# Count matrices by plain scatters of multiplicities, spread one-hots on ScalarE

**Trace summary.** The page is one execution under the profiler, slowest core; times in us unless marked ns, Lnnn a source line. Parts: engine busy times, 40 slices in busy tenths (PEclk is TensorE's granted clock), DMA queues, the critical chain, the costliest instruction groups (busy, mean ns, idle before and its releaser), DMA issues. The chain is left out here.

```text
span 6213.4 us, 117344 instructions
## 1 busy us (share of the span) xinstructions
PE 4829.3 (78%) x25939; PEld 3069.7 (49%) x26234; DVE 2363.3 (38%) x7290; ACT 898.4 (14%) x2431; POOL 3672.7 (59%) x3615
## 2 busy tenths in 40 slices
PE   1402478888588887788885888868888779999999
PEld 0201344445344444444443445434445458888888
DVE  5843844545433334333334333343333442000003
ACT  1610000000200002000002000020000133222222
POOL 2888866777577775777766777757777424000006
PEclk9995589999699997899997999979999889999999
DMA  6263266666466665566655666656666542111114
GB/s 232 0 74 11 9 176 184 182 179 181 145 194 185 187 194 163 177 194 188 193 162 179 189 189 187 192 153 190 192 184 188 165 148 93 49 61 52 59 35 124
DMA packets 461802, 907.26 MB, mean 146 GB/s; under 512 B 157442, under 2 KB 284191, under 8 KB 449135
## 3 DMA queue, kind: packets, MB, share of 16 engines
q0 software_dynamic: 250192, 627.20, 37.2%
q1 hardware_dynamic: 157630, 147.03, 7.6%
q10 hardware_dynamic: 53856, 131.73, 6.2%
HBM read 779.74 MB, written 125.94 MB: 146 GB/s over the span
## 5 line engine op out<-in xcount | busy, mean ns | idle before, releaser
L1060 POOL DMA_INDIRECT sets<-rows,index x2960 | 2801.6, 946 | 1065.7 <-issue 910.3
L1516 PE MATMUL bank<-sets,row_out 128*128 x3206 | 1254.5, 423 | 441.6 <-SPq L1012 341.0
L1565 PE MATMUL bank<-resid,arena 128*128 128x512 bf16 x3700 | 1249.0, 380 | 0.0
L1517 PE MATMUL bank<-sets,row_out 128*128 x3280 | 979.0, 298 | 137.0 <-SPq L1012 112.8
L1567 PE MATMUL bank<-sets,arena 128*128 128x256 bf16 x3920 | 1069.9, 273 | 13.1 <-issue 2.4
L1243 DVE TENSOR_SCALAR row_out<-arena,neg_base 128x128 bf16 x2640 | 723.5, 339 | 608.1 <-issue 408.5
L1516 PEld LDWEIGHTS bank<-sets,row_out 128*128 x3280 | 345.1, 105 | 1016.5 <-issue 779.6
L376 POOL DMA_INDIRECT dense<-one,sets x320 | 541.6, 1692 | 198.4 <-issue 96.7
L2045 PE MATMUL bank<-sets,arena 128*128 128x256 f32 x2480 | 640.0, 385 | 3.9 <-DVEq L2150 3.7
L1565 PEld LDWEIGHTS bank<-resid,arena 128*128 128x128 bf16 x3920 | 384.2, 98 | 521.4 <-issue 107.9
L1089 ACT ACTIVATE index<-arena x740 | 152.2, 206 | 3238.6 <-PE bank L1517 2062.7
(11 more groups left out here) (333 smaller groups left out, 4477.8 us busy)
## 6 DMA issues: line engine op xcount, KB each, us to landing
arena<-dense ACTq DMA_DIRECT2D x80, 1184.0 KB, 5.9
sets<-rows,index POOLq DMA_INDIRECT x2960
arena<-dense ACTq DMA_DIRECT2D x81, 384.0 KB
rows<-resid SPq DMA_DIRECT2D x56, 512.0 KB, 3.0
expert_out<-arena SPq DMA_DIRECT2D x109, 256.0 KB, 2.2
dense<-feat_t SPq DMA_DIRECT2D x16, 1568.2 KB, 46.0
rows<-sets SPq DMA_DIRECT2D x56, 256.0 KB, 3.4
arena<-expert_in SPq DMA_DIRECT2D x54, 256.0 KB, 2.7
```

The costliest lines, as they stand in the source:

```text
L1060: pool.indirect_dma_start(got0_words[:, j, 0:W0 // 2] if first else got[:, j, :], None, rows0 if first else rows, bass.IndirectOffsetOnAxi ...
L1516: pe.matmul(to, ones, rows_here[:, ds(from_here + j * wide, 2 * D)], start=start, stop=False)
L1517: mm = pe.matmul(to[:, D:2 * D], ones, rows_here[:, ds(from_here + (j * wide + 2 * D), D)], start=False, stop=stop)
L1565: pe.matmul(bank[:, 5, 0:2 * D], dense_in_sb[:, u * P:(u + 1) * P], high_parts[:, u, :], start=u == 0, stop=False)
```

**Starting point.**

| | us |
|---|---|
| time, median of 3 (lowest to highest) | 6209.21 (6206.09 to 6219.92) |
| profiled execution, its own time | 6215.78 |
| span of the profile | 6213.4 |
| PE busy | 4829.3 (78%) |
| GpSimd (POOL) busy | 3672.7 (59%) |
| VectorE (DVE) busy | 2363.3 (38%) |
| ScalarE (ACT) busy | 898.4 (14%) |
| the 320 scatters of `dense`, busy | 541.6 |

**Reference program.**

```python
x = x + gnn(layernorm(x), stack([src, dst]), edge_attr_4, ...)
x = x + ffn(layernorm(x), ...)

# gnn
deg = segment_sum(ones(E), col, n)
norm = dinv[row] * dinv[col]            # dinv = deg ** -0.5
for l in range(5):
    edge_fea = concatenate([edge_attr[:, 3:] @ ew1[l], edge_attr[:, 0:3] @ ew2[l]], -1)
    msg = norm[:, None] * (h[row] + edge_fea)
    agg = segment_sum(msg, col, n)
    h = relu(concatenate([h, agg], 1) @ mlp_w[l] + mlp_b[l])
    h = batchnorm(h)                     # and relu, but in the last layer
```

**Modification.** Each scatter now writes a value in place of adding 1: `times` holds, for each edge, one plus the number of edges with the same cell in an earlier round, in the windows of its own partition, one before and two after. The last of the rounds that write a cell so leaves the full count. To see the partition before, the windows are loaded from one window earlier. The rounds are split 7, 3 and 10 over the three blocks (before: 8, 5 and 7). In the third block the one-hots that spread the edge sums' indices, one compare on VectorE, become two activations on ScalarE, |x - lane| and then relu(1 - that).

```diff
-    ROUNDS = (8, 13, WIN)
+    ROUNDS = (7, 10, WIN)
...
+        times = sets[:, 3 * SET + 2 * NTR * WIN:3 * SET + 2 * NTR * WIN + NTR * WIN // 2].bitcast(BF16)\
+            .rearrange("p (i j) -> p i j", j=WIN)
...
+        here = slice(WIN, 2 * WIN)
+        def equal_of(j):
+            a = NTR * LAGS * j * (j - 1) // 2
+            return feat_t[:, 1, :].bitcast(BF16)[:, a:a + NTR * LAGS * j].rearrange("p (i n) -> p i n", i=NTR)
...
-                pool.indirect_dma_start(dense, bass.IndirectOffsetOnAxis(ap=scatter_at[:, i, j:j + 1], axis=0), one[:], None,
-                                        element_offset=i * ROOM, compute_op=ALU.add).then_inc(scattered[i // 4], 16)
+                pool.indirect_dma_start(dense, bass.IndirectOffsetOnAxis(ap=scatter_at[:, i, j:j + 1], axis=0), times[:, i, j:j + 1], None,
+                                        element_offset=i * ROOM).then_inc(scattered[i // 4], 16)
...
-                dve.tensor_scalar(valid, off_w[:, :, 0:WIN], 0.0, None, ALU.is_ge)
-                link(dve.scalar_tensor_tensor(valid, off_w[:, :, 0:WIN], float(P), valid, ALU.is_lt, ALU.mult))
+                link(dve.tensor_scalar(valid, off_w, 0.0, None, ALU.is_ge))
+                link(dve.scalar_tensor_tensor(valid, off_w, float(P), valid, ALU.is_lt, ALU.mult))
+                link(dve.scalar_tensor_tensor(cell, cell, trash[:], valid, ALU.subtract, ALU.mult))
+                link(dve.tensor_scalar(cell, cell, trash[:], None, ALU.add))
...
+                for j in range(1, WIN):
+                    last = dve.tensor_tensor(equal_of(j).rearrange("p i (d j) -> p i d j", j=j),
+                                             cell[:, :, :].rearrange("p i (d j) -> p i d j", j=WIN)[:, :, :, 0:j],
+                                             cell[:, :, WIN + j:WIN + j + 1].unsqueeze(3).to_broadcast([P, NTR, LAGS, j]),
+                                             ALU.is_equal)
+                link(last)
+                dve.memset(same[:, :, 0], 0.0)
+                for j in range(1, WIN):
+                    last = dve.tensor_reduce(same[:, :, j], equal_of(j), AX_X, ALU.add)
+                link(last)
+                link(dve.tensor_scalar(times, same, 1.0, None, ALU.add))
                 dve.wait_ge(clash_summed, 1)
...
-                        from_here = flat[ds(at, (P - 1) * WIN + LOOK)]
+                        from_here = flat[ds(at - WIN, (P - 1) * WIN + LOOK)]
...
+                for n in range(NTR * NL):
+                    act.wait_ge(spread_in, n + 1)
+                    if n >= 2:
+                        act.wait_ge(spread_used, n - 1)
+                    act.activation(spread[:, n % 2, :], bank[:, n % 2, :], ACT.Abs, bias=lane).then_inc(spread_far, 1)
+                    act.wait_ge(spread_far, n + 1)
+                    act.activation(spread[:, n % 2, :], spread[:, n % 2, :], ACT.Relu, bias=1.0, scale=-1.0)\
+                        .then_inc(spread_taken, 1)
...
-                def spread_rows(n):
-
-                    dve.wait_ge(spread_in, n + 1)
-                    if n >= 2:
-                        dve.wait_ge(spread_used, n - 1)
-                    dve.tensor_scalar(spread[:, n % 2, :], bank[:, n % 2, :], lane, None, ALU.is_equal)\
-                        .then_inc(spread_taken, 1)
...
                 for i in range(NTR):
-                    for n in range(NL):
-                        spread_rows(i * NL + n)
-                        if n == 1 and i:
-                            pick(i - 1)
-                pick(NTR - 1)
+                    pick(i)
```

More of the change, by code:

```diff
@@ L198, in build @@
         cell = feat_t[:, 0, NP - 2 * WS:NP - WS].rearrange("p (i j) -> p i j", j=LOOK)
-        valid = feat_t[:, 0, NP - 2 * WS - NTR * WIN:NP - 2 * WS].rearrange("p (i j) -> p i j", j=WIN)
-        assert 4 * WS <= NP and ROOM_W // 2 + 1 <= NP - 2 * WS - NTR * WIN and 3 * NTR * WIN <= 1024
+        valid = feat_t[:, 0, NP - WS:NP].rearrange("p (i j) -> p i j", j=LOOK)
+        here = slice(WIN, 2 * WIN)
+        PAIRS = NTR * LAGS * WIN * (WIN - 1) // 2
+        assert 4 * WS <= NP and ROOM_W // 2 + 1 <= NP - 2 * WS and 3 * NTR * WIN <= 1024 and PAIRS // 2 <= NP and LAGS == 4
+        def equal_of(j):
+            a = NTR * LAGS * j * (j - 1) // 2
+            return feat_t[:, 1, :].bitcast(BF16)[:, a:a + NTR * LAGS * j].rearrange("p (i n) -> p i n", i=NTR)
         trash = sb("trash", [P, 1])
-        one = sb("one", [P, 1], BF16)
         ones_col = sb("ones_col", [P, P], BF16)
@@ L391, in _ @@
                     sp.dma_start(s, d).then_inc(attr_loaded, 16)
-                sp.wait_ge(zeros_ready, 3)
+                sp.wait_ge(zeros_ready, 2)
                 for i in range(NTR):
@@ L415, in _ @@
                 pool.iota(trash[:], [[0, 1]], CELLS, 1, **imp).then_inc(consts, 1)
-                pool.memset(one[:], 1.0).then_inc(zeros_ready, 1)
                 pool.memset(ones_col[:], 1.0).then_inc(zeros_ready, 1)
@@ L484, in _ @@
                 link(dve.tensor_tensor(first_z, first_c, some, ALU.mult))
-                link(dve.tensor_scalar(starts, triples(first_z, 2), float(WIN_MAX), None, ALU.min))
+                link(dve.tensor_scalar(starts, triples(first_z, 2), float(WIN_MAX), 1.0, ALU.min, ALU.max))
                 dve.tensor_scalar(starts_i[:], starts, float(P), None, ALU.mult).then_inc(starts_ready, 1)
                 link(dve.tensor_tensor(fits[:], triples(last_c, 2), starts, ALU.subtract))
-                dve.tensor_scalar(fits[:], fits[:], float(WIN), None, ALU.is_lt)
+                link(dve.tensor_scalar(fits[:], fits[:], float(WIN), None, ALU.is_lt))
+                dve.scalar_tensor_tensor(fits[:], triples(first_z, 2), 1.0, fits[:], ALU.is_ge, ALU.mult)
                 dve.wait_ge(x_in[0], 16)
@@ L499, in _ @@
                 link(dve.scalar_tensor_tensor(cell, src_lo, float(NT * P), off_w, ALU.mult, ALU.add))
-                dve.tensor_scalar(valid, off_w[:, :, 0:WIN], 0.0, None, ALU.is_ge)
                 link(dve.scalar_tensor_tensor(cell, src_hi, float(P), cell, ALU.mult, ALU.add))
-                link(dve.scalar_tensor_tensor(valid, off_w[:, :, 0:WIN], float(P), valid, ALU.is_lt, ALU.mult))
-                link(dve.tensor_tensor(clash, cell[:, :, 0:WIN], cell[:, :, WIN:2 * WIN], ALU.is_equal))
-                link(dve.tensor_tensor(same, cell[:, :, 0:WIN], cell[:, :, 2 * WIN:3 * WIN], ALU.is_equal))
+                link(dve.tensor_scalar(valid, off_w, 0.0, None, ALU.is_ge))
+                link(dve.scalar_tensor_tensor(valid, off_w, float(P), valid, ALU.is_lt, ALU.mult))
+                link(dve.scalar_tensor_tensor(cell, cell, trash[:], valid, ALU.subtract, ALU.mult))
+                link(dve.tensor_scalar(cell, cell, trash[:], None, ALU.add))
+                link(dve.tensor_tensor(clash, cell[:, :, here], cell[:, :, 2 * WIN:3 * WIN], ALU.is_equal))
+                link(dve.tensor_tensor(same, dst_w[:, :, here], dst_w[:, :, 3 * WIN:4 * WIN], ALU.is_equal))
                 link(dve.tensor_tensor(clash, clash, same, ALU.add))
[L506 to L509, removed]
+                link(dve.tensor_tensor(clash, clash, valid[:, :, here], ALU.mult))
+                link(dve.tensor_tensor(same, dst_w[:, :, here], dst_w[:, :, WIN + 1:2 * WIN + 1], ALU.is_gt))
                 link(dve.tensor_tensor(clash, clash, same, ALU.add))
@@ L515, in _ @@
                 link(dve.tensor_tensor(light[:], light[:], fits[:], ALU.mult))
-                link(dve.tensor_tensor(valid, valid, light[:].unsqueeze(2).to_broadcast([P, NTR, WIN]), ALU.mult))
-                link(dve.scalar_tensor_tensor(same, cell[:, :, 0:WIN], trash[:], valid, ALU.subtract, ALU.mult))
+                link(dve.scalar_tensor_tensor(same, cell[:, :, here], trash[:],
+                                              light[:].unsqueeze(2).to_broadcast([P, NTR, WIN]), ALU.subtract, ALU.mult))
                 dve.tensor_scalar(scatter_at, same, trash[:], None, ALU.add).then_inc(scatter_ready, 1)
@@ L568, in _ @@
                 for i in range(NTR):
-                    at = act.value_load(starts_i[0:1, i:i + 1], min_val=0, max_val=WIN_MAX * P)
+                    at = act.value_load(starts_i[0:1, i:i + 1], min_val=P, max_val=WIN_MAX * P)
                     for flat, into in ((dst, dst_w), (src, src_w)):
-                        from_here = flat[ds(at, (P - 1) * WIN + LOOK)]
+                        from_here = flat[ds(at - WIN, (P - 1) * WIN + LOOK)]
                         act.dma_start(into[:, i, :], bass.AP(from_here.tensor, from_here.offset, [[WIN, P], [1, LOOK]],
@@ L601, in _ @@
                     turn_edges(pe, i)
-                pe.wait_ge(zeros_ready, 3)
+                pe.wait_ge(zeros_ready, 2)
                 pe.wait_ge(clash_ready, 1)
@@ L944, in build @@
         spread_taken = sem("spread_taken")
+        spread_far = sem("spread_far")
         spread_used = sem("spread_used")
@@ L1434, in _ @@
                 dve.tensor_copy(ident_b, ident[:])
```

(2 more changed lines are left out.)

**After the run.** Run time went down by 2.1%.

The changed kernel took 6085.17 us in the median (6072.75 to 6089.06, 8 runs) beside 6211.68 us (6206.09 to 6222.66, 8 runs) for the kernel before. The ratio is 0.9789, with a 95% interval of 0.9778 to 0.98. The ratio is not the plain quotient of the two medians, which would be 0.9796; the medians lie 126.5 us apart.

The account below looks back on a forecast made before the run. GpSimd's 320 serial scatters were taken to set nearly all of the three-stage preparation, up to about 766 us. Savings of 44, 76 and 6 us sum to 126 us, layers unchanged: 6083 us, range 6045 to 6130 us.

Parts of the forecast that it names:

- The price of a plain scatter: GpSimd's scatters in the preparation: 971 ns, so 1.27 us with the gap behind, in place of 1.85 us for a scatter-add.
- The rival: Scatters: 1547 ns are the price of 2-byte elements, not of the addition; about 6244 us; chance of slower 0.07.
- 320 x 0.58 = 186 us: All 320 scatters of the preparation: 0.58 us less for each would be 186 us, but the stages have other ends.
- Stage one: First part of the preparation, 7 rounds: ends near 327 us in place of 371.8, 44 us less.
- new work: VectorE ahead of the first scatter: some 35 us, 31 us of it 38 instructions, plus four more wide operations.
- Stage two: Second part of the preparation, 3 rounds: VectorE's 80 us and the stores set it, near 84 us for 160, 76 less.
- stage three: Last part of the preparation, 10 rounds for 7: 228 us of the 234 before, so 6 us less.
- the slowing: VectorE holding up GpSimd's scatters in the preparation's last part: 24 us, as in the 112 scatters before.
- the sum of 126 us: Whole preparation: savings of 44, 76 and 6 us, with few us of doubt in each; the layers' work is the same.
- ScalarE's part: Last part of the preparation: takes 58.4 us of spreads from VectorE; two passes of some 0.7 us, 80 times, under GpSimd.

**Why the prediction was right, and where it was off.**

The main cause is the price of one scatter on GpSimd, 961 ns without the addition and 1547 ns with it. By GpSimd's own account, from the kernel before to the changed one: the 320 scatters into the count matrices took 541.6 us before and 377.1 us after (164.5 us less); the first one started 30.5 us later; GpSimd waited 10.6 us more at the two meetings of all engines; from its last scatter's end to the first read of the count matrices it was 1.5 us less. 164.5 - 30.5 - 10.6 + 1.5 = 124.9 us, which is the 766.1 us less 641.2 us at which the layers start. Without the cheaper scatter the gain is gone: the changed kernel with the addition put back took 6239.2 us, 0.37% more than the kernel before, with 1547 ns for each scatter; the kernel before with the addition alone taken out took 6112.0 us beside 6218.7, with 960 ns (it has no counting work, and a repeated cell holds 1). What in the issue of an accumulating scatter takes the further 0.59 us no run here shows.

**The price of a plain scatter** was taken from another plain scatter of the kernel, 971 ns into the expert rows, though that one moves whole rows and this one 2-byte elements. It was 961 ns. The rival, that small elements were what cost 1547 ns, would have made the kernel slower; the trace of the changed kernel, with 2-byte elements at 961 ns, rules it out.

**Not all of it comes through.** The prediction did not take 320 x 0.58 = 186 us but went stage by stage, because all engines meet twice. Stage one was forecast to end near 327 us, set by VectorE with 35 us of new work; it ended at 326.4 us, but by two misses that cancel. The new work ahead of the first scatter was 30.5 us (14.1 us of compares, 13.8 us of reductions, and wider operations for all four windows), so VectorE was through at 319.2 us and not at 324; and the engines left together 7.2 us behind it, where in the kernel before they had left 3.1 us behind GpSimd's last scatter. What made that meeting longer no run shows. GpSimd, forecast to be through at 309 us, was at 316.8: its 112 scatters were slowed by 30 us and not by the 17 of before (over 100 of them took 1.16 to 1.31 us for 0.96), which VectorE's own end just hid. Stage two was forecast at 84 us, set by the row stores and VectorE's plan in place of scatters; it took 79.8 us.

**The term that was mis-sized is stage three.** The forecast was 228 us in place of 234, with the same 24 us of slowing of GpSimd by VectorE as before. Stage three took 235.0 us to the first read of `dense`, where the kernel before took 234.5 with three rounds fewer: nothing was gained. The miss is the slowing: the 160 scatters took 184.8 us, 31 us over 160 x 0.96, and the forecast had 24. Stage two, 4 us shorter than forecast, made up for a good part of it, which is why the sum of 126 us came so near; that much of it is luck.

How the slowing looks, in the changed kernel's timeline of VectorE and GpSimd for one tile of stage three:

```profile
481.47 0.96 POOL L383 DMA_INDIRECT dense<-sets  x1 [0.30 <-issue]
...
482.02 2.82 DVE L1492 TENSOR_TENSOR row_out<-arena,sets 128x2560 bf16<-128x2560 bf16 x1
...
482.73 2.94 POOL L383 DMA_INDIRECT dense<-sets  x1 [0.30 <-issue]
...
485.98 0.96 POOL L383 DMA_INDIRECT dense<-sets  x1 [0.30 <-issue]
...
486.65 1.24 DVE L1481 TENSOR_TENSOR sets<-bank,row_out 128x490 f32<-128x490 f32 x2 [0.72 <-PE bank L1723]
...
487.24 0.96 POOL L383 DMA_INDIRECT dense<-sets  x1 [0.30 <-issue]
...
487.92 1.17 DVE L1484 TENSOR_REDUCE sets<-sets 128x20 f32<-128x980 f32 x1
...
488.51 0.96 POOL L383 DMA_INDIRECT dense<-sets  x1 [0.30 <-issue]
```

The scatter that starts at 482.73 us ends at 485.67 us, 0.83 us behind the 2.82 us compare of two SBUF operands (482.02 to 484.84 us). That happens 16 times, once a tile, and 16 x some 1.95 us are the 31 us. Beside the product with one operand in PSUM (L1481) and beside the reduction (L1484) the scatter keeps its 0.96 us. The Trainium skill, SBUF — State Buffer, section "Who interferes with whom", says that a VectorE instruction with two SBUF inputs contends with a GpSimd instruction that reads SBUF, and that one with at most one SBUF input outside its two-port modes and a reduction don't: this trace agrees, with 2.94 us beside the first kind and 0.96 us beside the other two. The same section infers that a `tensor_tensor` does not stall a DMA issued by GpSimd, since building descriptors needs the write side; for these indirect scatters the 2.94 us for 0.96 say otherwise, and the measurement decides.

The slowing grew with the shorter scatter. One that is under way when the compare starts is not held: the scatter from 481.47 us keeps its 0.96 us. The next one waits out what is left of the compare. A scatter-add of 1.55 us covers more of it: in the kernel before one ran from 599.34 us, the compare from 599.53 to 602.34 us, and the next scatter-add from 601.19 us took 2.58 us, 1.03 us more than alone; after, it is 1.98 us more. The price also hangs on where in the compare the next scatter happens to start: with the spreads back on VectorE in the changed kernel the compare began just ahead of a scatter, and most of the 16 took some 3.54 us. Over all 320 the time above 1547 ns was 46.6 us before; above 0.96 us it was some 70 us after. Of the 186 us that the price alone promised, GpSimd got 164.5.

**ScalarE's part** was taken to stay under GpSimd, with two passes of some 0.7 us; they took 0.68 and 0.63 us. The prediction named no gain of its own for it. In the kernel before, the move alone let the layers begin only 5.8 us sooner (6210.7 us beside 6218.7), as the scatter-adds ended last in any case. Once the scatters are cheap it is the second cause of the gain. With the addition alone taken out of the kernel before, GpSimd was done 66 us ahead of VectorE, and from the first scatter to the layers it took 545.5 us; the changed kernel with the rounds split as before, 8, 5 and 7, which has the same scatters and the spreads on ScalarE, took 486.5 us, 59 us less. Giving stage three 10 rounds in place of 7 fills that gap in another way: with that split and the spreads back on VectorE it was 509.4 us, and 496.2 us in the changed kernel. So there the move is worth 13 us, 10 of them in stage three, where the scatters took 184.8 us and 194.8 us with the spreads on VectorE.

**The counting** costs its full length: without it the kernel took 6057.4 us, 27.8 us less than the changed kernel's 6085.2. **The new split of the rounds** was no part of the gain once ScalarE had the spreads: with 8, 5 and 7 rounds in place of 7, 3 and 10 the changed kernel's layers began 9.6 us sooner, at 631.6 us, and it took 6076.7 us.

**What to carry to other kernels.**

Where a chain of DMA issues on one engine sets a stage, look at the price of each form of issue in the kernel's own trace: 128 accumulated elements cost 1547 ns here and 128 plain ones 961, and 28 us of counting on VectorE bought 164 us of GpSimd. Work ahead of such a chain costs its full length, and what follows it is only waiting; work beside it costs what it holds up. Go stage by stage when engines meet: a saving per instruction times the count (186 us) is an upper bound, and who sets each stage after the change has to be asked anew: here a cheaper scatter alone would have left VectorE last in stage three, and part of the saving lost.

**What the runs showed of the hardware that was not expected.**

A compare of two SBUF operands on VectorE holds back the issue of a scatter that starts within it until it is through, and then the scatter takes nearly its own price: it ended 0.83 us behind the compare both in the changed kernel, shown above (485.67 us behind 484.84), and in the one with the spreads on VectorE, where the scatter began almost with the compare and took 3.54 us (506.98 us behind 506.15):

```profile
503.33 2.82 DVE L1492 TENSOR_TENSOR row_out<-arena,sets 128x2560 bf16<-128x2560 bf16 x1
503.44 3.54 POOL L383 DMA_INDIRECT dense<-sets  x1 [0.30 <-issue]
```

In the kernel before a scatter-add ended 1.43 us behind (603.77 us behind 602.34):

```profile
599.34 1.55 POOL L376 DMA_INDIRECT dense<-one,sets  x1 [0.31 <-issue]
599.53 2.81 DVE L1473 TENSOR_TENSOR row_out<-arena,sets 128x2560 bf16<-128x2560 bf16 x1
601.19 2.58 POOL L376 DMA_INDIRECT dense<-one,sets  x1 [0.30 <-issue]
```

So a cheaper issue loses a larger share to VectorE: some 70 of 377.1 us after, 46.6 of 541.6 before. A kernel that keeps its two-operand compares out of the stretches where GpSimd issues was not tried.
